# AV matmuls of four heads gathered into one 512-column batch in a sparse-attention layer on eight cores

## The chip, the cores and the metric
One Trainium2 chip, all 8 cores, each running the same program on its own data. A time is device microseconds of the slowest core. The cores don't talk to each other. Core c works on batch c // 2 and on every second block of 128 queries of it (8 of 16 blocks, 1024 query rows).

## The reference, cut to what matters
Input is x of 4 x 2048 x 4096, float32, 32 query heads and 8 KV heads of dimension 128. One post-norm layer: attention, residual, layer norm, a gated low-rank expert block, residual, layer norm.

```python
q = rope(x @ wq.T); k = rope(x @ wk.T); v = x @ wv.T      # 32, 8, 8 heads of 128
scores = q @ k.T / sqrt(128)                              # k, v repeated for 4 query heads each
chunk_max = scores (causal) -> max over chunks of 16 keys
chunk_mask = the 8 chunks with the largest chunk_max, per query and head
allowed = causal & (chunk_mask | key < 128 | key > query - 128)
out = softmax(where(allowed, scores, NEG)) @ v
x = layernorm(x + out @ wo.T)
G = softmax over the top 16 of 64 gate scores x @ Wr.T, zero elsewhere
x = layernorm(x + 2 * sum_k G_k * (x @ A_k.T) @ B_k.T)
```

## The kernel before
The kernel is written by hand, engine by engine, with semaphores; instructions of an engine run in the order of the code. Stages, with a barrier between them: K and V projections and rotary (L116 to L209), Q projection (L211 to L268), attention (L270 to L495), output projection (L497 to L536), residual and layer norm (L538 on), the expert block, and residual and layer norm once more. K, V, Q stay in SBUF as Kfm, Vtm, Qfm.

**The attention stage** runs over 8 units (i = 0 to 7, one block of 128 queries each) and in a unit over 32 heads. Unit i has Nk = 256(i+1) keys, that is ntile = 2(i+1) tiles of 128 keys. For head h the order is:

- PE: scores into PSUM psS (L372), up to 512 keys a matmul, and the causal mask added over the last W = min(384, Nk) keys with an identity matmul (L381).
- PE: what is still due of head h-1, in `emit_pt_av`: for each group of up to 4 key tiles, a matmul of Ebuf (the exponentials) with the diagonal dgrz of 1/sum, which transposes and normalises them into ptr[j] (L318); ACT copies ptr[j] to PT as bf16 (L325); then AV: for every key tile a matmul with the V tile as weights and 128 columns of PT as moving data, accumulated in pso (L335).
- DVE, at the same time: chunk maxima Cm (L393, L396), the 8 largest (L401), the negated maximum ngm (L404), the threshold (L406), the 0/1 mask (L408, L410), the additive mask mnegb (L412), and tqb for the last W keys (L421).
- ACT: `emit_oevac` copies pso to ou (L346) once AV is done. In ACT's order it stands ahead of the mnT copy.
- PE: mnegb is transposed (L427), ACT copies it to mnT (L429), and PE adds it to psS, expanded to 16 keys a chunk by e16gb (L433; only for the nmid = Nk - W keys ahead of the last W, so not in unit 0), and tqb for the last W (L443).
- ACT: exponentials from psS to Ebuf with the sums in zparts (L453, L462). DVE: the sum, its reciprocal, its cast to bf16 (L472 to L477). GpSimd: the diagonal dgrz (L480).

Ebuf and PT exist once, dgrz and rzb twice. psS has 2048 columns: with up to 1024 keys (units 0 to 3) heads alternate between its halves, beyond that each head uses it from the start, so the next head's scores wait for the exponentials bank by bank (`bank_free`). The four heads 4k to 4k+3 share KV head k. At the end of a unit the last head's part of `emit_pt_av` and `emit_oevac` follows, then four transfers of ou to oscr, for which ACT waits.

Of the kernel before, what the change touches and what calls it, by code (L numbers as in the profile page):

```python
# [6 lines left out]
F32 = mybir.dt.float32  # L7
BF16 = mybir.dt.bfloat16
# [48 lines left out]
def build(p: P):  # L57
    nc = p.nc
# [32 lines left out]
    sync, gp, vec, sc, te = nc.sync, nc.gpsimd, nc.vector, nc.scalar, nc.tensor  # L91
# [16 lines left out]
    Vtm = sb("Vtm", [128, 16 * 1024], BF16)  # L108
# [17 lines left out]
    with contextlib.ExitStack() as s1:  # L126
# [15 lines left out]
        for pas in range(2):  # L142
            wT = wkT if pas == 0 else wvT
            for tt in range(4):
                with contextlib.ExitStack() as sp:
                    pk = [sp.enter_context(nc.psum_tensor(f"pk{pas}{tt}{j}", [128, 512], F32))
                          for j in range(8)]
                    for ch in range(32):
# [10 lines left out]
                        for kb in range(8):  # L159
                            ins = te.matmul(pk[kb][:], wkvt[b][:, kb * 128:(kb + 1) * 128], xbt[b][:],  # L160
                                            start=(ch == 0), stop=(ch == 31))
                        guard[b] = p.inc(ins, "ST")
                    if pas == 0:
# [3 lines left out]
                        for kb in range(8):  # L167
# [7 lines left out]
                                                           start=True, stop=True), "ST")  # L175
# [6 lines left out]
                            dst = Kfm[:, kb * S + tt * 512: kb * S + (tt + 1) * 512]  # L182
# [6 lines left out]
                if pas == 1:  # L189
                    with contextlib.ExitStack() as sp:  # L190
                        trp = [sp.enter_context(nc.psum_tensor(f"trv{tt}{j}", [128, 1024], BF16))
                               for j in range(2)]
                        for tb in range(4):
                            j = tb % 2
# [3 lines left out]
                            for vb in range(8):  # L198
                                ins = te.transpose(trp[j][:, vb * 128:(vb + 1) * 128],
                                                   vstage[:, vb * 512 + tb * 128: vb * 512 + (tb + 1) * 128],  # L200
                                                   identb[:])
                            tv = p.inc(ins, "ST")
                            p.w(sc, "ST", tv)
                            dst = Vtm[:, (tt * 4 + tb) * 1024: (tt * 4 + tb + 1) * 1024]
# [4 lines left out]
    with contextlib.ExitStack() as s1:  # L209
# [13 lines left out]
        with contextlib.ExitStack() as sp:  # L223
            pq = [sp.enter_context(nc.psum_tensor(f"pq{j}", [128, 512], F32)) for j in range(8)]
            for g in range(8):
                for ch in range(32):
# [9 lines left out]
                    for ob in range(4):  # L236
                        for hf in range(2):
                            ins = te.matmul(pq[ob * 2 + hf][:], wqt[b][:, ob * 128:(ob + 1) * 128],  # L238
                                            xot[b][:, hf * 512:(hf + 1) * 512],
                                            start=(ch == 0), stop=(ch == 31))  # L240
                    guard[b] = p.inc(ins, "ST")
                rot_done = {0: 0, 1: 0}
                for ob in range(4):
                    h = g * 4 + ob
# [11 lines left out]
                                                   start=True, stop=True), "ST")  # L256
                    for hf in range(2):
# [8 lines left out]
                        dst = Qfm[:, h * OWN + hf * 512: h * OWN + (hf + 1) * 512]  # L266
# [3 lines left out]
    with contextlib.ExitStack() as s2:  # L270
        sb2 = lambda n, sh, dt: s2.enter_context(nc.sbuf_tensor(n, sh, dt))
        Ebuf = sb2("Ebuf", [128, 2048], BF16)
        PT = sb2("PT", [128, 2048], BF16)
        Cm = sb2("Cm", [128, 128], F32)
        t8 = sb2("t8", [128, 8], F32)
        thr = sb2("thr", [128, 1], F32)
# [10 lines left out]
        ou = sb2("ou", [128, NH * 128], BF16)  # L287
        p.w(vec, "SV")
        p.inc(vec.memset(mnegb[:], 0.0), "SV")
        with contextlib.ExitStack() as sp:  # L290
            psS = sp.enter_context(nc.psum_tensor("psS", [128, 2048], F32))
            ptr = [sp.enter_context(nc.psum_tensor(f"ptr{j}", [128, 512], F32)) for j in range(2)]
            ptrM = sp.enter_context(nc.psum_tensor("ptrM", [128, 128], BF16))
            pso = sp.enter_context(nc.psum_tensor("pso", [128, 128], F32))
            bank_free = [("SV", 0)] * 4
            trg = {0: ("SV", 0), 1: ("SV", 0)}
            dg_guard = {0: 0, 1: 0}
# [3 lines left out]
            ss_oevac = 0  # L301
            t_av_prev = 0
            t_pt_last = 0

            def emit_pt_av(st):
                nonlocal t_av_prev, t_pt_last
                (i, h, ntile, ss_exp, sg_dg, kvh, hp) = st
                ngr = (ntile + 3) // 4
                ev = {}
                for g in range(ngr):  # L310
                    j = g % 2
                    nt = min(4, ntile - g * 4)
                    p.w(te, "SG", sg_dg)
                    gs, gv = trg[j]
                    p.w(te, gs, gv)
                    for t in range(nt):
                        kt = g * 4 + t
                        ins = te.matmul(ptr[j][:, t * 128:(t + 1) * 128],  # L318
                                        Ebuf[:, kt * 128:(kt + 1) * 128], dgrz[hp][:],
                                        start=True, stop=True)  # L320
                    tv = p.inc(ins, "ST")
                    p.w(sc, "ST", tv)
                    if g == 0:
                        p.w(sc, "ST", t_av_prev)
                    ev[g] = p.inc(sc.copy(PT[:, g * 512: g * 512 + nt * 128],  # L325
                                          ptr[j][:, 0:nt * 128]), "SS")
                    trg[j] = ("SS", ev[g])
                t_pt_last = p.cnt["ST"]
                dg_guard[hp] = t_pt_last
                for kt in range(ntile):  # L330
                    p.w(te, "SS", ev[kt // 4])
                    if kt == 0:
                        p.w(te, "SS", ss_oevac)
                    vsl = Vtm[:, kt * 1024 + kvh * 128: kt * 1024 + (kvh + 1) * 128]
                    ins = te.matmul(pso[:], vsl, PT[:, kt * 128:(kt + 1) * 128],  # L335
                                    start=(kt == 0), stop=(kt == ntile - 1))
                t_av = p.inc(ins, "ST")
                t_av_prev = t_av
                return (h, t_av)

            def emit_oevac(st):
                nonlocal ss_oevac
                (h, t_av) = st
                p.w(sc, "ST", t_av)
                p.w(sc, "SS")
                ss_oevac = p.inc(sc.copy(ou[:, h * 128:(h + 1) * 128], pso[:]), "SS")  # L346

            for i in range(NUNIT):
                Nk, W = _nk(i), _w(i)
# [3 lines left out]
                ntile = Nk // 128  # L353
# [567 lines left out]
```

How the kernel before makes its waits and increments, by code:

```python
    def inc(self, instr, name, k=1):  # L48
        instr.then_inc(self.sems[name], k)
        self.cnt[name] += k
        return self.cnt[name]
# [1 line left out]
    def w(self, eng, name, val=None):  # L53
        eng.wait_ge(self.sems[name], self.cnt[name] if val is None else val)
```

## Time and profile before

| | us |
|---|---|
| median of 2 runs | 6153.26 (6133.58 and 6172.94) |
| profiled execution | 6132.4 |
| its span on the slowest core (core 4) | 6130.9 |
| spans of the 8 cores | 6095.2 to 6130.9 |
| attention stage on core 4, from about 1727 to the last L335 | about 2485 |
| TensorE busy over the span | 3297.7 (54%) |
| VectorE busy over the span | 1578.4 (26%) |
| ScalarE busy over the span | 1174.1 (19%) |
| mean granted clock, die 0 and die 1 | 0.667 and 0.672 |

The page of the profile is made from one execution on the slowest core. It has the busy time of each engine, the span in 40 equal slices, the chain of work that ended last, and the costliest groups of instructions by line.
### The profile page before, as it was taken

To read this page: it belongs to the slowest core of one execution; us is meant where nothing else is said; L and a number is where in the kernel's file an instruction comes from. 1 tells how busy PE (TensorE), PEld (TensorE's weight loads), DVE (VectorE), ACT (ScalarE), POOL (GpSimd) and SP (SyncE) were. 2 spreads that over 40 slices of the span, in tenths; PEclk is the share of its full clock that TensorE was granted. 3 is DMA by queue.
4 is the path that set the end of the run, shared out by engine and by line. 5 is a ranking of instruction groups with operands and counts; after the bars stand their busy time and mean duration, and the time that the engine had idled before them with its cause. 6 is when DMAs were issued, how large, how long until landed. Compare 5 with 4: busy or idle time off the path is not lost.

```text
span 6130.9 us, 59399 instructions; the slowest of 8 cores (6095.2 to 6130.9 us)
## 1 busy us (share of the span) xinstructions
PE 3297.7 (54%) x14696; PEld 1456.1 (24%) x14944; DVE 1578.4 (26%) x3829; ACT 1174.1 (19%) x3020; POOL 834.7 (14%) x1700
## 2 busy tenths in 40 slices
PE   5656665665633444555566666666777511275300
PEld 1222221222211122222222333333233211132100
DVE  1120002112144333333333333331000133211223
ACT  0000000000012333334444444442000022100011
POOL 2323332332300000000000000001122100121000
PEclk8989888888855555555555555557888755587655
DMA  8888897786800000000000000004777634473333
GB/s 127 126 116 126 129 140 107 117 129 102 129 8 8 8 1 8 1 8 1 8 1 1 8 1 8 1 1 92 165 176 166 143 123 124 120 160 66 76 130 117
DMA packets 408701, 471.29 MB, mean 77 GB/s; under 512 B 168064, under 2 KB 284800, under 8 KB 404032
## 3 DMA queue, kind: packets, MB, share of 16 engines
q0 software_dynamic: 207360, 252.27, 28.5%
q1 hardware_dynamic: 201024, 215.19, 11.4%
q8 instruction: 149, 2.44, 0.2%
q14 instruction: 168, 1.38, 0.1%
HBM read 652.41 MB, written 67.11 MB: 117 GB/s over the span
## 4 chain that ended last, share of the span: by engine, by line
PE 30%; DMA 22%; DVE 15%; ACT 15%; issue 12%; POOL 2%; another core or an unknown queue 2%; SPq 2%; DVEq 1%; ACTq 1%; POOLq 0%; PEldq 0%
DMA wqt<-wqT 6%; ACT Ebuf L453 6%; PE pw L521 5%; PE pso L335 4%; PE pq L238 3%; DMA wkvt<-wkT 3%; ACT Ebuf L462 3%; PE ptr L318 3%; PE pk L160 3%; PE psS L433 3%; DMA wot<-woT 3%; DMA wkvt<-wvT 2%; PE pB L797 2%; PE psS L443 2%; ACT PT L325 2%
## 5 line engine op out<-in xcount | busy, mean ns | idle before, releaser
L160 PE MATMUL pk<-xbt,wkvt 128*128 128x512 bf16 x2006 | 499.2, 394 | 202.7 <-DMA wkvt<-wkT 85.4
L238 PE MATMUL pq<-xot,wqt 128*128 128x512 bf16 x2008 | 500.7, 395 | 191.8 <-DMA wqt<-wqT 158.1
L521 PE MATMUL pw<-oft,wot 128*128 128x512 bf16 x2007 | 470.1, 390 | 170.7 <-DMA oft<-oscr 123.1
L318 PE MATMUL ptr<-dgrz,Ebuf 128*128 128x128 bf16 x2304 | 310.5, 302 | 398.3 <-POOL dgrz L480 333.1
L372 PE MATMUL psS<-Kfm,Qfm 128*128 128x512 bf16 (+1 forms) x605 | 321.7, 551 | 286.6 <-ACT Ebuf L453 174.9
L325 ACT CAST PT<-ptr 128x512 bf16<-128x512 f32 (+1 forms) x640 | 322.5, 545 | 629.4 <-PE ptr L318 625.7
L480 POOL TENSOR_SCALAR_AFFINE_SELECT dgrz<-rzb 128x128 bf16<-128x128 bf16 x256 | 74.8, 292 | 2443.5 <-DVE rzb L477 2424.3
L335 PE MATMUL pso<-PT,Vtm 128*128 128x128 bf16 x2304 | 331.2, 273 | 101.2 <-ACT PT L325 100.8
L453 ACT ACTIVATE Ebuf<-psS,ngm 128x512 bf16<-128x512 f32 (+2 forms) x512 | 300.6, 587 | 443.9 <-PE psS L443 414.4
L462 ACT ACTIVATE Ebuf<-psS,ngm 128x128 bf16<-128x128 f32 (+2 forms) x352 | 170.1, 483 | 943.1 <-PE psS L372 912.3
L472 DVE TENSOR_REDUCE zz<-zparts 128x1 f32<-128x3 f32 (+4 forms) x256 | 40.0, 156 | 1153.7 <-ACT Ebuf L462 1153.7
L318 PEld LDWEIGHTS ptr<-dgrz,Ebuf 128*128 128x128 bf16 x2304 | 210.1, 131 | 519.6 <-issue 510.2
L160 PEld LDWEIGHTS pk<-xbt,wkvt 128*128 128x128 bf16 x2048 | 191.5, 100 | 509.5 <-issue 333.6
L238 PEld LDWEIGHTS pq<-xot,wqt 128*128 128x128 bf16 x2048 | 192.3, 100 | 502.2 <-issue 326.5
L521 PEld LDWEIGHTS pw<-oft,wot 128*128 128x128 bf16 x2048 | 198.4, 100 | 442.1 <-issue 234.9
L335 PEld LDWEIGHTS pso<-PT,Vtm 128*128 128x128 bf16 x2304 | 242.9, 109 | 190.9 <-issue 140.9
L393 DVE TENSOR_REDUCE Cm<-psS 128x8 f32<-128x128 f32 (+6 forms) x224 | 244.5, 1091 | 118.3 <-PE psS L381 108.4
L433 PE MATMUL psS<-e16gb,mnT 128*128 128x512 bf16 (+2 forms) x446 | 170.0, 480 | 146.3 <-ACT mnT L429 141.8
L230 POOL DMA_DIRECT2D xot<-xoT x256 | 135.3, 529 | 581.5 <-PE pq L238 560.1
L152 POOL DMA_DIRECT2D xbt<-xbT x256 | 135.5, 529 | 543.9 <-PE pk L160 505.6
L512 POOL DMA_DIRECT2D wot<-woT x256 | 135.1, 528 | 504.2 <-PE pw L521 450.9
L249 DVE CAST qbst<-pq 128x512 bf16<-128x512 f32 x32 | 22.1, 692 | 672.4 <-PE pq L238 567.5
(118 smaller groups left out, 3275.1 us busy)
## 6 DMA issues: line engine op xcount, KB each, us to landing
xot<-xoT POOLq DMA_DIRECT2D x256, 256.0 KB, 5.6
oft<-oscr SPq DMA_DIRECT2D x256, 256.0 KB, 4.5
xbt<-xbT POOLq DMA_DIRECT2D x256, 128.0 KB, 5.7
wkvt<-wkT POOLq DMA_DIRECT2D x128, 256.0 KB, 7.3
wkvt<-wvT POOLq DMA_DIRECT2D x128, 256.0 KB, 7.0
wqt<-wqT POOLq DMA_DIRECT2D x256, 128.0 KB, 6.8
wot<-woT POOLq DMA_DIRECT2D x256, 128.0 KB, 4.4
x1t<-x1Tscr SPq DMA_DIRECT2D x96, 256.0 KB, 3.7
```

The source lines that it names most:

```text
L152: p.inc(gp.dma_start(out=xbt[b][:], in_=xbT[ch * 128:(ch + 1) * 128, tt * 512:(tt + 1) * 512]), f"QA{b}", 16)
L160: ins = te.matmul(pk[kb][:], wkvt[b][:, kb * 128:(kb + 1) * 128], xbt[b][:], start=(ch == 0), stop=(ch == 31))
L238: ins = te.matmul(pq[ob * 2 + hf][:], wqt[b][:, ob * 128:(ob + 1) * 128], xot[b][:, hf * 512:(hf + 1) * 512], start=(ch == 0), stop=(ch == ...
L318: ins = te.matmul(ptr[j][:, t * 128:(t + 1) * 128], Ebuf[:, kt * 128:(kt + 1) * 128], dgrz[hp][:], start=True, stop=True)
L325: ev[g] = p.inc(sc.copy(PT[:, g * 512: g * 512 + nt * 128], ptr[j][:, 0:nt * 128]), "SS")
L335: ins = te.matmul(pso[:], vsl, PT[:, kt * 128:(kt + 1) * 128], start=(kt == 0), stop=(kt == ntile - 1))
L372: ins = te.matmul(psS[:, base + off: base + off + n], qsl, Kfm[:, kvh * S + off: kvh * S + off + n], start=True, stop=True)
L393: p.inc(vec.tensor_reduce(Cm[:, 0:ncmid], src, AX.X, ALU.max), "SV")
L433: ins = te.matmul(psS[:, base + off: base + off + n], mnT[:], e16gb[:, off:off + n], start=False, stop=True, skip_group_check=True)
L453: ssv = p.inc(sc.activation(Ebuf[:, off:off + n], psS[:, base + off: base + off + n], AF.Exp, bias=ngm[:, 0:1], accum_out=zparts[:, zcol:z ...
L462: ssv = p.inc(sc.activation(Ebuf[:, off:off + n], psS[:, base + off: base + off + n], AF.Exp, bias=ngm[:, 0:1], accum_out=zparts[:, zcol:z ...
L521: ins = te.matmul(pw[blk * 2 + hf][:], wot[b][:, blk * 128:(blk + 1) * 128], oft[b][:, hf * 512:(hf + 1) * 512], start=(ch == 0), stop=(ch ...
```

## The change
AV is no longer done for each head but once for the four heads of a KV group, since they share the V tiles. PT holds 16 key tiles x 512 columns: tile kt of head h goes to columns kt*512 + (h % 4)*128 on. PT grows from 2048 to 8192 bf16 elements a partition, pso from 128 to 512 float32. The transposes and the PT copies stay with each head, the copies now write runs of 128 elements at a distance of 512. At the head with h % 4 == 3, all PT copies are awaited, and AV is ntile matmuls of 512 columns; after it one ou copy of 512 columns takes the place of four of 128. Only the first copy of a group (h % 4 == 0, g == 0) waits for the previous AV. For the other three heads `emit_pt_av` returns None, and `emit_oevac` is not called.

```diff
-        PT = sb2("PT", [128, 2048], BF16)
+        PT = sb2("PT", [128, 16 * 512], BF16)
-            pso = sp.enter_context(nc.psum_tensor("pso", [128, 128], F32))
+            pso = sp.enter_context(nc.psum_tensor("pso", [128, 512], F32))
                 (i, h, ntile, ss_exp, sg_dg, kvh, hp) = st
+                hh = h % 4
                 ngr = (ntile + 3) // 4
-                ev = {}
...
-                    if g == 0:
+                    if hh == 0 and g == 0:
                         p.w(sc, "ST", t_av_prev)
-                    ev[g] = p.inc(sc.copy(PT[:, g * 512: g * 512 + nt * 128],
-                                          ptr[j][:, 0:nt * 128]), "SS")
-                    trg[j] = ("SS", ev[g])
+                    dst = PT[:].rearrange("q2 (kt s) -> q2 kt s", s=512)
+                    ev = p.inc(sc.copy(dst[:, g * 4: g * 4 + nt, hh * 128:(hh + 1) * 128],
+                                       ptr[j][:, 0:nt * 128].rearrange("q2 (t s) -> q2 t s", s=128)), "SS")
+                    trg[j] = ("SS", ev)
                 t_pt_last = p.cnt["ST"]
                 dg_guard[hp] = t_pt_last
-                for kt in range(ntile):
-                    p.w(te, "SS", ev[kt // 4])
-                    if kt == 0:
-                        p.w(te, "SS", ss_oevac)
-                    vsl = Vtm[:, kt * 1024 + kvh * 128: kt * 1024 + (kvh + 1) * 128]
-                    ins = te.matmul(pso[:], vsl, PT[:, kt * 128:(kt + 1) * 128],
-                                    start=(kt == 0), stop=(kt == ntile - 1))
-                t_av = p.inc(ins, "ST")
-                t_av_prev = t_av
-                return (h, t_av)
+                if hh == 3:
+                    ev_all = p.cnt["SS"]
+                    for kt in range(ntile):
+                        p.w(te, "SS", ev_all)
+                        if kt == 0:
+                            p.w(te, "SS", ss_oevac)
+                        vsl = Vtm[:, kt * 1024 + kvh * 128: kt * 1024 + (kvh + 1) * 128]
+                        ins = te.matmul(pso[:], vsl, PT[:, kt * 512:(kt + 1) * 512],
+                                        start=(kt == 0), stop=(kt == ntile - 1))
+                    t_av = p.inc(ins, "ST")
+                    t_av_prev = t_av
+                    return (h, t_av)
+                return None
...
-                ss_oevac = p.inc(sc.copy(ou[:, h * 128:(h + 1) * 128], pso[:]), "SS")
+                ss_oevac = p.inc(sc.copy(ou[:, (h - 3) * 128:(h + 1) * 128], pso[:]), "SS")
```

## Rows read from the trace of the kernel before

**Rows 1.** Windows, unit 7: stretch, length, busy us (instructions) by engine, PEclk, DMA
```profile
3806.00:4216.00 410.00, 262.87 (x1341) 134.40 (x1362) 145.40 (x375) 192.59 (x501) 9.36 (x32) 0.55 0.01 2
```

**Rows 2.** Chain of waits over unit 7 (3806 to 4206), shares by line
```profile
by line: ACT Ebuf L453 21.9%; issue 14.5%; PE pso L335 11.5%; PE ptr L318 10.0%; PE psS L433 9.1%; ACT Ebuf L462 5.3%; PE psS L372 4.5%; ACT PT L325 3.6%; PE psS L381 3.5%; PE psS L443 3.3%; DVE Cm L393 3.3%; ACT mnT L429 2.1%; PE ptrM L427
```

**Rows 3.** Timeline, one slot of unit 7: start us, us, engine, line, out<-in [idle <-releaser]
```profile
3859.11 0.29 POOL L480 TENSOR_SCALAR_AFFINE_SELECT dgrz<-rzb 128x128 bf16<-128x128 bf16 x1 [12.88 <-DVE rzb L477]
...
3861.79 1.08 ACT L325 CAST PT<-ptr 128x512 bf16<-128x512 f32 x2 [0.33 <-PE ptr L318]
...
3861.98 2.21 PE L335 MATMUL pso<-PT,Vtm 128*128 128x128 bf16 x16
...
3863.77 0.23 DVE L412 TENSOR_SCALAR mnegb<-M 128x128 bf16<-128x128 f32 x1
...
3864.25 0.27 PE L427 MATMUL ptrM<-identb,mnegb 128*128 128x128 bf16 x1
3864.34 0.27 ACT L346 CAST ou<-pso 128x128 bf16<-128x128 f32 x1 [1.47 <-PE pso L335]
3864.61 0.27 ACT L429 COPY mnT<-ptrM 128x128 bf16<-128x128 bf16 x1
...
3865.02 1.55 PE L433 MATMUL psS<-e16gb,mnT 128*128 128x512 bf16 x4 [0.50 <-ACT mnT L429]
```

**Rows 4.** Timeline, one slot of unit 5
```profile
3202.81 0.29 POOL L480 TENSOR_SCALAR_AFFINE_SELECT dgrz<-rzb 128x128 bf16<-128x128 bf16 x1 [11.33 <-DVE rzb L477]
...
3205.20 1.70 PE L335 MATMUL pso<-PT,Vtm 128*128 128x128 bf16 x12
...
3205.49 0.58 ACT L325 CAST PT<-ptr 128x512 bf16<-128x512 f32 x1 [0.33 <-PE ptr L318]
3206.89 0.21 DVE L412 TENSOR_SCALAR mnegb<-M 128x96 bf16<-128x96 f32 x1
...
3207.35 0.27 PE L427 MATMUL ptrM<-identb,mnegb 128*128 128x128 bf16 x1 [0.46 <-ACT ou L346]
```

**Rows 5.** Line L427, what ended PE's idle time before it: us, times
```profile
  DVE mnegb L412: 46.9, 62
```

**Rows 6.** Timeline, one slot of unit 1
```profile
2006.08 0.29 POOL L480 TENSOR_SCALAR_AFFINE_SELECT dgrz<-rzb 128x128 bf16<-128x128 bf16 x1 [6.97 <-DVE rzb L477]
...
2007.36 0.58 ACT L325 CAST PT<-ptr 128x512 bf16<-128x512 f32 x1 [2.32 <-PE ptr L318]
...
2008.19 0.68 PE L335 MATMUL pso<-PT,Vtm 128*128 128x128 bf16 x4 [0.98 <-ACT PT L325]
...
2008.86 0.27 PE L427 MATMUL ptrM<-identb,mnegb 128*128 128x128 bf16 x1
```

**Rows 7.** Matmuls of 512 columns: timeline of unit 3, then windows on L521
```profile
2540.18 1.06 PE L372 MATMUL psS<-Kfm,Qfm 128*128 128x512 bf16 x2
...
4226.20:4230.70 4.50, 4.45 (x11) 1.61 (x12) 0.00 (x0) 0.00 (x0) 0.28 (x1) 0.50 0.13 21
4230.80:4239.00 8.20, 8.13 (x37) 3.52 (x36) 0.00 (x0) 0.00 (x0) 2.26 (x5) 1.00 0.83 178
```

**Rows 8.** Timeline, one slot of unit 0
```profile
1802.35 0.37 ACT L325 CAST PT<-ptr 128x256 bf16<-128x256 f32 x1 [2.10 <-PE ptr L318]
...
1804.15 0.37 PE L443 MATMUL psS<-tqb,identb 128*128 128x256 bf16 x1 [0.75 <-DVE tqb L421]
```

**Rows 9.** Timeline, the end of unit 5 and the first scores of unit 6
```profile
3387.02 0.58 ACT L325 CAST PT<-ptr 128x512 bf16<-128x512 f32 x1 [0.33 <-PE ptr L318]
3388.33 1.65 PE L372 MATMUL psS<-Kfm,Qfm 128*128 128x512 bf16 x4
```

**Rows 10.** A rise of the clock in unit 7: timeline of PE, and windows
```profile
4015.05 0.48 PE L381 MATMUL psS<-cnegB,identb 128*128 128x384 bf16 x1 [0.15 <-PE psS L372]
...
4021.08 0.86 PE L433 MATMUL psS<-e16gb,mnT 128*128 128x512 bf16 x4 [0.50 <-ACT mnT L429]
...
4019.10:4025.90 6.80, 3.16 (x17) 1.45 (x16) 1.21 (x5) 3.44 (x11) 0.00 (x0) 1.00 0.00 0
```

## Prediction
> **What bounds the kernel now.** I looked first at spans and clocks of the cores: all eight lie within 0.6% of each other, so one core's trace stands for all. The change touches only the attention stage, so I cut that into its eight units by windows. [rows 1] is its last unit: TensorE, VectorE and ScalarE are busy for 64%, 35% and 47% of it, so none is full, and the granted clock is 0.55 (in units 0 to 6 the same view has 0.50, TensorE at 1.2 GHz). A stage in which nothing is full is a chain of waits. The chain over unit 7 [rows 2] spreads over exponentials (L453), AV matmuls (L335), normalising transposes (L318) and masks (L433). By that view alone AV is 11.5% of the unit. But a chain names one engine even where two end together, so I read single heads by timeline.
>
> A slot here is the time from one L480 (the 1/sum diagonal of head h-1 is ready) to the next. In it PE does transposes and AV of head h-1, while DVE works on head h, down to the block mask L412. PE's next instruction in order is L427, the transpose of that mask, and after it come the mnT copy (L429), the mask matmuls (L433, L443), the exponentials and the next L480. So **L427's start decides the slot**, and there are two roads to it: AV on PE, L412 on DVE. In unit 7 [rows 3], counted from L480 at 3859.11: the last PT copies end 3.76 us in (3862.87), AV ends 5.08 in (3864.19), L412 ends 4.89 in (3864.00), L427 starts 5.14 in (3864.25). In unit 5 [rows 4] L412 ends at 3207.10 and L427 starts at 3207.35, though AV was over at 3206.90. Each time it is 0.25 us after L412. So DVE sets L427, and AV only just fits under it; the trace puts 46.9 us of PE's idle time before L427 down to L412, its largest releaser but issue [rows 5].
>
> **The change part by part.** For heads 0, 1, 2 of a KV group AV and its ou copy are gone. L427 still starts 0.25 us after L412, since DVE's chain is untouched: gain 0. The ou copy (0.27 us) ran beside L427, and the mnT copy began 0.09 us after L427's end (3864.52, then 3864.61), which the reply to another engine costs anyway: gain 0. From both sides: nothing is added, so not a loss; above, if half of the 0.25 us were AV's doing, 0.12 x 192 slots = 23 us would be gained. I take 0, since unit 5 shows the 0.25 with AV over.
>
> For head 3 there is the AV lump. It starts 0.25 us after the last PT copy, as AV does where it waits for its only copy (2007.94 to 2008.19, [rows 6]); before, AV began under the last copies. It then issues nt matmuls of 512 columns (nt = 2(i+1) for unit i). At 1.2 GHz the trace has such matmuls in [rows 7]: 11 start in 4.5 us, and two take 1.06 us, of which the last one's own latency is about 0.6. I take 0.427 (512 columns at 1.2 GHz). The weight loads (0.1 us each) hide under it. L427 stands behind all of them in PE's order, so it starts at last copy + 0.25 + 0.427 nt, if that is later than L412 + 0.25. In each slot, from its L480:
> unit 7: 3.76 + 0.25 + 6.83 = 10.84 against 5.14 now: +5.70
> unit 5: 3.26 + 0.25 + 5.12 = 8.63 against 4.54: +4.09
> unit 1: 1.86 + 0.25 + 1.71 = 3.82 against 2.78: +1.04
> unit 0 [rows 8]: copy over at 1802.72, lump at 1803.82, before L443 at 1804.15, which waits for L421: 0.
> Then, what is late next: the ou copy, now 512 wide (as L325 on the page: 0.585 us, two in 1.08), stands ahead of the mnT copy on ACT and waits for the lump's end. It begins some 0.33 us after L427's start (0.18 for the last matmul's tail, 0.15 for the reply, as 3864.19 to 3864.34) and holds ACT for 0.5: mnT begins 0.85 after L427's start instead of 0.36. That is +0.5 in units 1 to 7. So 1.54, 4.59 and 6.20 for units 1, 5 and 7, and on the straight line between neighbours 2.3, 3.07, 3.83 for units 2, 3, 4 and 5.4 for unit 6. The sum over one lump in each unit is 26.9 us.
>
> How many: eight lumps in a unit. Seven lie in slots; the eighth ends the unit, with no DVE chain beside it, but the next unit's scores (L372) stand behind it on PE. At the end of unit 5 [rows 9] L372 began at 3388.33; with the lump it is 3387.60 + 0.25 + 5.12 = 3392.97: +4.64, about the same price. **8 x 26.9 = 215 us if the clock stays at 1.2 GHz.** The oscr transfers behind the last ou copy run beside the next unit's scores and shift with them.
>
> PT copies: same elements and instruction, but the output is four runs of 128 elements at a distance of 512. No row has such an output. Below: 0 (a run is 256 bytes long). Above: four separate 128-wide copies, 4 x 0.27 = 1.08 against 0.585, +0.5 each. I take 0, nearest to the 512-wide copy that it remains. The wait of head 0's first copy for the previous lump is over long before, since a whole slot has passed.
>
> **The clock.** A lump is dense. What rows show [rows 10]: in unit 7 PE worked almost without a break from 4015.05, and the granted clock rose at 4019.1, 4 us later, stayed high for 6.8 us, and L433 x4 took 0.86 us instead of 1.55. After the stage L521 ran dense from 4226.25, and the clock rose at 4230.7, 4.5 us later; from then on there are 37 starts in 8.2 us, 0.22 us each [rows 7]. So I let a lump run 4.4 us at 1.2 GHz and the rest at 2.4. The Trainium skill (TensorE: Matmul & The Clock Gate, "What's actually happening") says that the throttled clock is the default and that activity releases it; the trace agrees, and it speaks for the change: with a release at each lump's first matmul the sum would be +79 us, without one +215. Unit 7: (6.83 - 4.4)/2 = 1.2, and 0.7 on L433: 1.9. Unit 5: 0.36 and about 0.5: 0.85. Unit 6: 1.4. Unit 4, whose lump is 4.27 us: 0.2. That is 4.35, x 8 = 35 us back. From both sides: 0, and 136 by rival (b).
>
> **Sum.** +215 - 35 = +180 us on the profiled execution's 6132.4: 6312 us, +2.9%. The two times shown have a median of 6153.3, 21 above the profiled one, and are 39 apart; the range has to carry that.
>
> **The rivals.**
> (a) The clock gives nothing back, lumps run at 1.2 GHz to the end. For it: a granted clock of 0.50 nearly everywhere. Against: both rises above. 6132 + 215 = 6347. It is the upper part of my own case.
> (b) The clock is at 2.4 GHz from each lump's first matmul and through the masks behind it. 70 tiles (units 1 to 7) x 0.205 = 14.3 saved, masks 2.7 (0.7 in unit 7, less with fewer matmuls): 26.9 - 17.0 = 9.9, x 8 = 79: 6211, within 2%. For it: unit 7's rise, which held for 6.8 us. Against: PE idles beside the exponentials, and the clock was back at 0.50 after those 6.8 us. The skill's rule named above, taken at its fastest, is this way.
> (c) Not slower: AV is on the path in every slot, as the chain's 11.5% would have it. Then three slots of four lose their AV, at about 0.13 us a tile 2304 x 3/4 x 0.13 = 225, and 192 ou copies of 0.27 = 52: 6312 - 277 = 6035, 1.6% faster. It decides only where AV's end lies more than 0.25 us behind L412's; in unit 7 it lies 0.19 behind, in unit 5 it lies before it.
> (d) The strided copies cost 0.5 us more each. With 1, 1, 2, 2, 3, 3, 4, 4 copies a head in units 0 to 7 the lumps start later by 20 x 0.5 x 8 = 80, and in units 6 and 7 ACT reaches the mnT copy about 0.4 late in the other 48 slots, 19: 6411.
>
> **How the numbers follow.** Mine, with (a) as its edge, 0.78 (own range 6260 to 6370); (b) and what lies towards it 0.12; (c) 0.05; (d) 0.05. The predicted time is that of mine, 6312. Leaving out (c), (d) and half of (b), 0.16 in all, and adding the 21 us of the median above gives 6235 to 6385. A measurement of this kernel can tell about 2% from no change, which is 6276 by the median. Slower by more than that: mine less its lowest edge, and (d): 0.81. Within: (b), that edge and most of (c): 0.16. Faster: 0.03.
>
> **What would show it.** The attention stage is longer by 180 us and all else as before. In slots without a lump L427 is still 0.25 us after L412 and a slot of unit 7 still takes 13.1 us; in unit 7's lump slots L427 is 4 to 6 us later, and PE frees it. L335 x576 starts every 0.43 us in units 1 to 4, partly every 0.22 in units 5 to 7, where the granted clock is above before. L325 takes 0.585. Wrong in size: L325 longer (d), or a granted clock above 0.8 in unit 7 (b). Wrong in kind: slots without a lump shorter by 1 us or more (c).

## The result and the profile after

The changed kernel takes 6324.4 us (median), the kernel before 6161.5 over the runs made beside it. The ratio is 1.0276, with a 95% interval of 1.0227 to 1.0326: slower by 2.8%, against the 2.9% forecast. (The ratio leaves out the runs in which the cores of one die ran longer at a lower clock, so it is not exactly the quotient of the two medians.) Its profiled execution has a span of 6331.8 us on core 1. Between the two traces I compare core 1 with core 1, since the cores differ by up to 1%; unless another core is named, numbers of both are from it (the rows ahead of the prediction are core 4's, where the stage has the same length within 1 us).

The attention stage, from the first score matmul to the last ou copy, grew from 2489.5 us to 2660.3, by 170.8. The forecast was 180. The lines of the page that answer to the AV matmuls, the PT copies and the mask's transpose (line, engine, operation, count | busy, mean ns | idle time before, releaser):

```profile
L326 ACT CAST PT<-ptr 128x512 bf16<-128x512 f32 (+1 forms) x640 | 322.8, 545 | 618.7 <-PE ptr L318 614.8
...
L338 PE MATMUL pso<-PT,Vtm 128*128 128x512 bf16 x576 | 230.6, 575 | 57.0 <-ACT PT L326 57.0
L431 PE MATMUL ptrM<-identb,mnegb 128*128 128x128 bf16 x224 | 58.9, 263 | 338.3 <-DVE mnegb L416 338.3
```

The PT copies with their runs of 128 elements at a distance of 512 are as long as before (545 ns in the mean in both pages). PE's busy time in AV fell from 331 to 231 us, and the kernel became slower: the busy share does not tell what is on the road. L431 is the old L427. Its idle time behind DVE's mask is 338 us now, against 48.3 (46.9 on core 4, [rows 5]): in slots without AV, PE stands idle and waits for DVE.

Here are two neighbouring slots of unit 7 in the timeline, the first without a lump, the second with one (start us, us, engine, line):

```profile
4098.55 0.29 POOL L484 TENSOR_SCALAR_AFFINE_SELECT dgrz<-rzb 128x128 bf16<-128x128 bf16 x1 [13.07 <-DVE rzb L481]
...
4103.02 0.23 DVE L416 TENSOR_SCALAR mnegb<-M 128x128 bf16<-128x128 f32 x1
...
4103.49 0.27 PE L431 MATMUL ptrM<-identb,mnegb 128*128 128x128 bf16 x1 [1.93 <-DVE mnegb L416]
...
4104.26 1.55 PE L437 MATMUL psS<-e16gb,mnT 128*128 128x512 bf16 x4 [0.50 <-ACT mnT L433]
...
4111.52 0.29 POOL L484 TENSOR_SCALAR_AFFINE_SELECT dgrz<-rzb 128x128 bf16<-128x128 bf16 x1 [12.68 <-DVE rzb L481]
...
4114.15 1.07 ACT L326 CAST PT<-ptr 128x512 bf16<-128x512 f32 x2 [0.33 <-PE ptr L318]
...
4115.47 4.98 PE L338 MATMUL pso<-PT,Vtm 128*128 128x512 bf16 x16 [0.93 <-ACT PT L326]
...
4116.19 0.23 DVE L416 TENSOR_SCALAR mnegb<-M 128x128 bf16<-128x128 f32 x1
...
4120.29 0.22 PE L431 MATMUL ptrM<-identb,mnegb 128*128 128x128 bf16 x1
4120.60 0.59 ACT L350 CAST ou<-pso 128x512 bf16<-128x512 f32 x1 [5.38 <-PE ptrM L431]
4121.09 0.27 ACT L433 COPY mnT<-ptrM 128x128 bf16<-128x128 bf16 x1
...
4121.50 0.86 PE L437 MATMUL psS<-e16gb,mnT 128*128 128x512 bf16 x4 [0.99 <-ACT mnT L433]
...
4127.93 0.29 POOL L484 TENSOR_SCALAR_AFFINE_SELECT dgrz<-rzb 128x128 bf16<-128x128 bf16 x1 [16.11 <-DVE rzb L481]
```

In the first slot the mask is ready at 4103.25 and its transpose starts 0.24 us later, as in [rows 3] and [rows 4]; taking AV away gained nothing. In the second the mask is ready at 4116.42, 4.90 us into the slot, but the transpose starts at 4120.29, behind 16 wide matmuls. The slot lasts 16.41 us instead of 12.97. The lump itself took 4.98 us where 16 at 0.427 would be 6.83: the clock rose in it. This is one of the cheaper lumps of the unit; here is how all come out.

Mean length of a slot (L480 to L480, L484 to L484), after less before, us, worked out from all slots of core 1, with what the prediction had:

| unit | slots without a lump (24) | slots with a lump (7) | forecast, with the clock's share |
|---|---|---|---|
| 0 | 0.02 | 0.03 | 0 |
| 1 | -0.06 | 1.40 | 1.54 |
| 2 | -0.05 | 2.09 | 2.3 |
| 3 | 0.02 | 2.74 | 3.07 |
| 4 | 0.01 | 2.81 | 3.63 |
| 5 | -0.05 | 3.06 | 3.74 |
| 6 | -0.10 | 4.09 | 4.0 |
| 7 | 0.46 | 3.85 | 4.3 |

Lump slots make 7 x 20.07 = 140 us of the 171, the other slots 24 x 0.25 = 6, and the units' ends the remaining 25. In unit 7 the split between the two columns depends on which slots of the kernel before had a stretch at the higher clock: on core 4 it is 0.32 and 4.23. Against the mean of all the unit's slots before, 12.88 us on core 1, it is 0.35 and 4.26.

The granted clock by unit, units 2, 5 and 7 of the changed kernel (stretch, length, busy us by engine, PEclk, DMA):

```profile
2166.00:2451.00 285.00, 120.24 (x494) 50.96 (x494) 102.02 (x386) 94.51 (x296) 9.35 (x32) 0.53 0.02 4
...
3129.00:3523.00 394.00, 208.70 (x774) 77.77 (x773) 130.52 (x384) 152.22 (x394) 9.28 (x33) 0.56 0.01 3
...
3957.60:4408.00 450.40, 257.99 (x977) 98.06 (x976) 144.79 (x372) 188.61 (x477) 9.35 (x32) 0.56 0.00 1
```

Before, units 0 to 6 had 0.50. In unit 7 the mean did not rise: it was 0.56 on core 1 before as well.

### The profile page after: what moved, and what is told of

Same layout as the page of the kernel before. It is cut to its first block, busy times and chain, and to the rows that moved or that the text cites. A ratio compares the mean times of both kernels' runs of the same rounds, so it can differ in the third digit from the quotient of the medians.

```text
span 6331.8 us, 53503 instructions; the slowest of 8 cores (6262.5 to 6331.8 us)
## 1 busy us (share of the span) xinstructions
PE 3315.3 (52%) x13216; PEld 1316.8 (21%) x13216; DVE 1577.3 (25%) x3829; ACT 1145.0 (18%) x2828; POOL 834.9 (13%) x1700
## 4 chain that ended last, share of the span: by engine, by line
PE 30%; DMA 21%; DVE 20%; ACT 13%; issue 12%; SPq 2%; POOL 1%; DVEq 1%; ACTq 0%; POOLq 0%; PEldq 0%
ACT Ebuf L457 6%; DMA wqt<-wqT 6%; PE pw L525 5%; PE pk L160 4%; PE pq L238 4%; PE pso L338 4%; PE psS L437 3%; DVE Cm L397 3%; ACT Ebuf L466 3%; DMA wkvt<-wkT 3%; DMA wot<-woT 3%; DMA wkvt<-wvT 3%; PE pB L801 2%; PE psS L447 2%; DVE Cm L400 2%
## 5 line engine op out<-in xcount | busy, mean ns | idle before, releaser
L160 PE MATMUL pk<-xbt,wkvt 128*128 128x512 bf16 x2048 | 550.0, 427 | 156.0 <-DMA wkvt<-wkT 64.5
L238 PE MATMUL pq<-xot,wqt 128*128 128x512 bf16 x2048 | 531.6, 415 | 179.0 <-DMA wqt<-wqT 138.0
L484 POOL TENSOR_SCALAR_AFFINE_SELECT dgrz<-rzb 128x128 bf16<-128x128 bf16 x256 | 74.8, 292 | 2610.1 <-DVE rzb L481 2590.3
L476 DVE TENSOR_REDUCE zz<-zparts 128x1 f32<-128x3 f32 (+4 forms) x256 | 40.0, 156 | 1307.6 <-ACT Ebuf L466 1307.6
L160 PEld LDWEIGHTS pk<-xbt,wkvt 128*128 128x128 bf16 x2048 | 206.5, 106 | 498.1 <-issue 412.9
L437 PE MATMUL psS<-e16gb,mnT 128*128 128x512 bf16 (+2 forms) x512 | 186.7, 475 | 147.4 <-ACT mnT L433 147.4
L338 PE MATMUL pso<-PT,Vtm 128*128 128x512 bf16 x576 | 230.6, 575 | 57.0 <-ACT PT L326 57.0
L431 PE MATMUL ptrM<-identb,mnegb 128*128 128x128 bf16 x224 | 58.9, 263 | 338.3 <-DVE mnegb L416 338.3
L580 PE MATMUL p4b<-identb,slb 128*128 128x128 bf16 x256 | 30.3, 307 | 316.4 <-DMA bufAb<-x1scr 313.2
```

What stands on the lines that cost most here:

```text
L338: ins = te.matmul(pso[:], vsl, PT[:, kt * 512:(kt + 1) * 512], start=(kt == 0), stop=(kt == ntile - 1))
L437: ins = te.matmul(psS[:, base + off: base + off + n], mnT[:], e16gb[:, off:off + n], start=False, stop=True, skip_group_check=True)
```

## The experiments

My theory: what decides is which of PE and DVE reaches the mask's transpose last. Before, DVE did, with AV just under it. The lump puts PE last in one slot of four by nearly its whole length, and the other three had nothing to give. The rivals: the wide ou copy, AV as such (c), the clock (a and b). Each ratio below is to the kernel before, run beside it on the same chip; the changed kernel's is 1.028. The changed kernel itself was not run again beside them.

**1. AV per head, one ou copy.** In the kernel before:
```diff
-                    ins = te.matmul(pso[:], vsl, PT[:, kt * 128:(kt + 1) * 128],
+                    ins = te.matmul(pso[:, (h % 4) * 128:(h % 4 + 1) * 128], vsl, PT[:, kt * 128:(kt + 1) * 128],
-                return (h, t_av)
+                return (h, t_av) if h % 4 == 3 else None
```

> The kernel before, with one part of the change alone: pso is 512 wide and one ou copy of 512 columns stands for four heads, but AV stays with each head, 128 columns at a time, as before. My theory: the loss comes from the lump of wide AV matmuls ahead of L427, so without it the time is that of the kernel before, ratio 0.995 to 1.005. Rival: the wide ou copy ahead of the mnT copy carries the loss (at most 64 copies x 0.5 us = 32 us): ratio 1.005. Rival c of the prediction, the 192 ou copies were on the path: up to 50 us faster, ratio 0.992.

Measured: 0.9987 (0.9953 to 1.0021). The ou copies carry neither a gain nor a loss that can be measured; both rivals' ratios, 1.005 and 0.992, lie outside the interval. The trace still shows the term that I had given the wide copy. Unit 1, a slot with it:
```profile
1953.48 0.26 PE L427 MATMUL ptrM<-identb,mnegb 128*128 128x128 bf16 x1
1953.64 0.59 ACT L346 CAST ou<-pso 128x512 bf16<-128x512 f32 x1 [1.08 <-PE pso L335]
1954.12 0.27 ACT L429 COPY mnT<-ptrM 128x128 bf16<-128x128 bf16 x1
```
The mnT copy starts 0.64 us after the transpose instead of 0.35; behind the lump, where the ou copy starts later still, it is 0.80 (4120.29 to 4121.09 above).

**2. Each wide matmul waits for its own PT copy.** In the changed kernel:
```diff
-                        p.w(te, "SS", ev_all)
+                        p.w(te, "SS", ev_g[kt // 4])      # ev_g[g] = ev, kept at each copy
```

> The changed kernel, but each wide AV matmul waits only for the PT copy of its own four tiles instead of for all of them. My theory: a lump is paid from its start, so it gets cheaper by its earlier start. In the slots of the kernel before AV starts 2.87, 2.73, 2.38, 2.28, 2.13, 2.11 us in (units 7 to 2), in the changed one 3.95, 3.9, 3.5, 3.1, 2.55, 2.33: 1.08 + 1.17 + 1.1 + 0.8 + 0.4 + 0.2 = 4.8 us, x 8 = 38 us at most, less where the clock's rise moves too. 6324 - 35 = 6290, ratio to the kernel before 1.022 (the changed kernel 1.028). Rival, the lump's end is set by something other than its start, as the clock: no gain, 1.028.

Measured: 1.0183 (1.0138 to 1.0229), 0.9 points better than the changed kernel. A slot of unit 7, from L486 at 4014.15:
```profile
4016.78 1.07 ACT L327 CAST PT<-ptr 128x512 bf16<-128x512 f32 x2 [0.33 <-PE ptr L319]
4016.97 4.57 PE L340 MATMUL pso<-PT,Vtm 128*128 128x512 bf16 x16
```
That is 57 us where I had 35. The stage is shorter by 52 to 59 us on each of the eight cores, so the difference is real, though the intervals of the two ratios touch and this one still holds my 1.022. The mean over unit 7's lump slots (core 5) tells what I had missed: 17.14 us before the edit, 14.88 with it, 2.26 less. The lump starts 2.82 us into the slot instead of 3.95, which is the 1.1 us of my theory, and the loss does go by the start. But from its start to the mask's transpose it takes 4.4 us instead of 5.6: the granted clock rises 1.7 to 2.3 us into the lump, where in the changed kernel it rises 2.8 to 5.5 us into it (core 1, unit 7). That half of unit 7's gain I had not in the sum. The edit also takes away the pause of 0.93 us between transposes and AV (the L338 row above). That the pause is what held the rise back is not shown: in unit 5, where the pause goes too, six of seven rises come 6.7 to 7.0 us into the slot, where five of seven came at 6.3 to 6.7 before the edit, and the lumps have less of the higher clock (0.56 us in the mean against 0.74).

**3. Two heads instead of four.** The changed kernel with hh = h % 2, PT and pso of 256 columns a tile, AV and ou copy at hh == 1:
```diff
-                if hh == 3:
+                if hh == 1:
...
-                        ins = te.matmul(pso[:], vsl, PT[:, kt * 512:(kt + 1) * 512],
+                        ins = te.matmul(pso[:], vsl, PT[:, kt * 256:(kt + 1) * 256],
```

> The changed kernel with AV gathered over two heads instead of four: 256 columns, 16 lumps of half the length in a unit. My theory prices a lump by what of it sticks out behind the mask: last copy + 0.25 + 0.213 nt less L427's start now, from the changed kernel's slots 2.28, 2.07, 1.51, 1.13, 0.87, 0.54, 0.12 us in units 7 to 1, and 0.25 each for the 256-wide ou copy ahead of the mnT copy: 10.3 us over a lump in each unit, x 16 = 164 us, less some 10 for the clock, which rises less behind such short lumps: ratio 1.025, about as slow as four heads. Rival, the cost goes by the size of the longest stretch on PE: half of it, ratio 1.014. Rival, AV's work is what counts and half is hidden: 1.00.

Measured: 1.0229 (1.0176 to 1.0281), with my 1.025 in the interval and both rivals outside it. Halving the lump leaves most of the loss, because the part that stuck out of it is met twice as often. In unit 7 a lump is 16 matmuls in 3.57 us:
```profile
4020.93 3.57 PE L338 MATMUL pso<-PT,Vtm 128*128 128x256 bf16 x16 [0.93 <-ACT PT L326]
```
From L484 at 4016.98 the transpose starts at 4024.30, 7.32 us in, 2.2 later than before; I had 2.28.

**4. The lump behind the masks.** In the changed kernel `emit_pt_av` only says what is due, and the same loop of wide matmuls stands after the mask matmuls; the ou copy stands after the exponentials:
```diff
                     t_mask = p.inc(ins, "ST")
+                    if pend_o is not None:
+                        pend_o = emit_av(pend_o)
```

> The changed kernel with the whole lump moved: it stands behind the mask matmuls of the next head (L447 in the changed kernel), beside the exponentials, instead of ahead of the mask's transpose; its ou copy stands behind the exponentials. The lump at a unit's end stays. My theory: only what outlasts the exponentials is paid, and the next scores behind it: about 1.7, 1.4, 1.8, 2.0, 1.5, 1.0, 0.6 us in units 7 to 1 (with the clock's share taken off in units 5 to 7), 10 us a lump over the units, x 7 = 70, and 24 for the eight lumps at the units' ends: 6154 + 94 = 6248, ratio 1.015. Rival, a lump costs the same wherever it stands (PE is the bound): ratio 1.028.

Measured: 1.0152 (1.0095 to 1.0209), as forecast, and the rival's 1.028 is outside the interval. The same matmuls in the same lump, elsewhere in PE's order, cost half as much. So it is the place and not the work. A part of the gain belongs to the ou copy, which moved too: at the +0.44 us that it cost ahead of the mnT copy in unit 7's lump slots, 49 such slots in units 1 to 7 make about 22 us by my estimate. The rest is where it was expected, in unit 7:
```profile
4068.14 5.58 PE L343 MATMUL pso<-PT,Vtm 128*128 128x512 bf16 x16
...
4073.43 0.29 POOL L489 TENSOR_SCALAR_AFFINE_SELECT dgrz<-rzb 128x128 bf16<-128x128 bf16 x1 [12.87 <-DVE rzb L486]
4073.56 1.03 PE L379 MATMUL psS<-Kfm,Qfm 128*128 128x512 bf16 x3
...
4079.89 0.27 PE L431 MATMUL ptrM<-identb,mnegb 128*128 128x128 bf16 x1 [2.79 <-DVE mnegb L419]
```
The lump outlasts the exponentials, the next head's scores (L379) come after it, when the diagonal (L489) is already there, and DVE can start on them only then: the transpose is 6.46 us into that slot instead of 5.15.

**5 and 6. A shorter DVE chain, in the kernel before and in the changed one.** The same edit in both:
```diff
-                    p.inc(vec.tensor_scalar(ngm[:], t8[:, 0:1], -1.0, None, ALU.mult), "SV")
-                    ...  # thr = min of t8; M01 = Cm >= thr; M01[:, 0:8] = 1; mnegb = (M01 - 1) * 1e30
+                    p.inc(vec.tensor_scalar(mnegb[:, 0:nch], Cm[:, 0:nch], t8[:, 7:8], -1e30,
+                                            ALU.is_lt, ALU.mult), "SV")
+                    p.w(vec, "SV")
+                    p.inc(vec.memset(mnegb[:, 0:8], 0.0), "SV")
...
+                    sv_ngm = p.inc(vec.tensor_scalar(ngm[:], t8[:, 0:1], -1.0, None, ALU.mult), "SV")  # after tqb
```

> The kernel before with a shorter DVE chain down to the block mask: the eighth largest is read from the sorted top 8, and the mask is one instruction (less-than, times -1e30) and a memset of the first 8 chunks; the negated maximum comes after tqb. The mask is ready 0.9 us earlier in a slot. My theory: in the kernel before AV ends with the mask, so most of the 0.9 us is lost behind AV: L427 gains 0.3 us in units 1 to 3, 0.4 in units 4 and 5, 0.15 in 6, 0.3 in 7, 0.9 in unit 0: about 3 us over the units, x 31 = 90 us, ratio 0.985. Rival, AV is not near the path: all 256 slots gain 0.9, 220 us, ratio 0.964. Rival c of the prediction, AV alone sets L427: ratio 1.00.

> The changed kernel with the same shorter DVE chain. My theory: the 184 slots without a lump have nothing on PE ahead of L427 (its L431), so they gain the whole 0.9 us, less where the last PT copy limits it; lump slots gain nothing. 184 x 0.85 = 156 us: 6324 - 156 = 6168, ratio 1.003 to the kernel before. Rival, PE or ACT limits these slots as in the kernel before: gain 80 us, ratio 1.015.

Measured: 0.9888 (0.9812 to 0.9965) in the kernel before, 1.0033 (1.0001 to 1.0065) in the changed one. My 0.985 and 1.003 lie in the intervals, the rivals' 0.964, 1.00 and 1.015 do not. The edit is worth 1.1% in the one and 2.4% in the other. In the kernel before AV now comes last (unit 7, slot from L476 at 3912.96):
```profile
3915.84 2.02 PE L335 MATMUL pso<-PT,Vtm 128*128 128x128 bf16 x16
3916.51 0.29 DVE L404 TENSOR_SCALAR mnegb<-Cm,t 128x128 bf16<-128x128 f32 x1
3916.93 0.07 DVE L407 MEMSET mnegb<- 128x8 bf16 x1
...
3917.87 0.22 PE L423 MATMUL ptrM<-identb,mnegb 128*128 128x128 bf16 x1
```
The mask is complete at 3917.00, with the memset; the transpose starts 0.87 us later, at AV's end. This is the best evidence for the reading on which the prediction stood: before, AV was not on the road, but it lay right beside it. And with the short chain AV is on it: in number 6 the slots without a lump are 0.3 to 0.9 us shorter than the same slots of number 5 in units 1 to 7 (core 1). Even so the changed kernel stays 1.5% slower of the two, 1.0033 against 0.9888, since its lumps cost what they did. It also says what the chain's 11.5% for AV [rows 2] was: in the chain two roads of equal length look like one.

**7 and 8. Quarters beside the exponentials, without and with the shorter chain.** PT is held twice. Of a group's key tiles a quarter is done behind the mask matmuls of each of the next four heads; the last group of a unit keeps AV per head:
```diff
+                    cuts = [ntile * q // 4 for q in range(5)] if kvh < 6 else [0, ntile]
+                    for q in range(len(cuts) - 1):
+                        due.append((h, kvh, cuts[q], cuts[q + 1], ntile, ev_all))
...
                     t_mask = p.inc(ins, "ST")
+                    if due:
+                        pend_o = emit_part()
```

> The changed kernel with PT held twice and the lump cut in four: a quarter of the key tiles behind the mask matmuls of each of the next four heads. The last but one KV group of a unit is one piece there, and the last group does AV per head as before, with one ou copy. My theory: quarters of up to 4 wide matmuls (1.7 us) lie beside the exponentials and cost nothing; what is left is the one undivided lump a unit, 10 us over the units: ratio 1.002. Rival, wide AV matmuls cost what PE works: 1.01 or more. Rival, PE relieved in each slot makes it faster than before: 0.99.

> Both: quarters beside the exponentials, and the shorter DVE chain. My theory: with AV off the road to L427 the shorter chain is worth its whole 0.9 us in the slots of the first seven groups: 224 x 0.88 = 197 us, and 0.3 in the last group's 32: 9 us. 6154 + 10 - 206 = 5958, ratio 0.968, faster than both kernels and than the kernel before with the shorter chain alone (0.985). Rival, something else comes next on that road (the last PT copies on ACT ahead of the mnT copy in units 6 and 7, 3.7 us in): about 0.975.

Measured: 0.9978 (0.9940 to 1.0016) and 0.964 (0.9589 to 0.969). Without the shorter chain, moving AV out of the way (all but one undivided lump and the last group of each unit) is worth nothing that can be measured: the road is DVE's. Both rivals of number 7, 1.01 and 0.99, lie outside its interval, but so does, just, my own 1.002: the kernel came out 0.4 points better than I had it, for a reason that stays open. In number 8 the interval holds my 0.968 and not the rival's 0.975. Mask chain and AV moved together are worth 3.6%, more than the 1.1% of the shorter chain alone. Unit 7, in number 8:
```profile
3704.76 0.29 DVE L431 TENSOR_SCALAR mnegb<-Cm,t 128x128 bf16<-128x128 f32 x1
3705.18 0.07 DVE L434 MEMSET mnegb<- 128x8 bf16 x1
...
3705.50 0.27 PE L447 MATMUL ptrM<-identb,mnegb 128*128 128x128 bf16 x1 [1.26 <-DVE mnegb L434]
...
3708.23 1.91 PE L361 MATMUL pso<-PT,Vtm 128*128 128x512 bf16 x4
3708.64 0.69 ACT L475 ACTIVATE Ebuf<-psS,ngm 128x512 bf16<-128x512 f32 x1 [2.52 <-PE psS L463]
```
The transpose waits for DVE alone, and the four wide matmuls start just ahead of the first exponential and end (3710.14) before the third starts (3710.39). The slot from L505 at 3701.21 to 3713.54 is 12.33 us.

**9. Every lump twice.** In the changed kernel, the second pass overwriting the first:
```diff
-                    for kt in range(ntile):
+                    for kt in [k for _ in range(2) for k in range(ntile)]:
```

> The changed kernel with every lump issued twice: the same ntile wide AV matmuls, then once more from the start, so 576 more matmuls of 512 columns, all ahead of the mask's transpose. The second pass overwrites the first, the result is unchanged. My theory, with a clock that rises some 4.4 us into a dense stretch: the second pass of units 4 to 7 runs at 2.4 GHz (0.22 a matmul), that of units 2 and 3 partly, those of units 0 and 1 at 1.2 GHz: 3.5, 3.1, 2.6, 2.2, 2.2, 2.2, 1.7, 0.6 us from unit 7 down, 18.1 x 8 = 145 us on the changed kernel: ratio 1.051. Rival a, the clock gives nothing back in a lump: 72 x 8 x 0.427 = 246 us: ratio 1.068. Rival b, 2.4 GHz from the start: 127 us and the changed kernel's own lumps explained by something else: 1.048.

Measured: 1.0488 (1.0451 to 1.0525), 2.1 points or about 131 us above the changed kernel; 246 us, a lump wholly at 1.2 GHz, is excluded. A lump of unit 7, then its transpose and masks:
```profile
4179.74 9.32 PE L338 MATMUL pso<-PT,Vtm 128*128 128x512 bf16 x32 [0.93 <-ACT PT L326]
4188.89 0.22 PE L431 MATMUL ptrM<-identb,mnegb 128*128 128x128 bf16 x1
4190.10 0.86 PE L437 MATMUL psS<-e16gb,mnT 128*128 128x512 bf16 x4 [0.99 <-ACT mnT L433]
```
32 matmuls from 4179.74 to the transpose, 9.15 us, are between 13.7 at 1.2 GHz and 7.0 at 0.22 each. By the start of the transpose (core 4 in both traces, means) the second pass costs 0.40 us a matmul in units 1 and 2, 0.33 and 0.30 in units 3 and 4, and 0.19 to 0.25 in units 5 to 7. The ratio lies at rival b's 1.048 rather than at my 1.051, and the interval holds both; but the 0.40 of units 1 and 2 speaks against a lump that is at 2.4 GHz from the start.

**10. One step less on the DVE chain.** Number 8 with the mask written from chunk 8 on and no memset (the first 8 chunks are zero from the start of the stage):
```diff
-                    p.inc(vec.tensor_scalar(mnegb[:, 0:nch], Cm[:, 0:nch], t8[:, 7:8], -1e30,
+                    p.inc(vec.tensor_scalar(mnegb[:, 8:nch], Cm[:, 8:nch], t8[:, 7:8], -1e30,
```

> The kernel with quarters beside the exponentials and the shorter DVE chain, one more step off that chain: the mask is written from chunk 8 on only, and the memset of the first 8 chunks (zero since the start) is dropped. My theory: in the 224 slots of the first seven groups the chain is still what L427 waits for, so one step of about 0.25 us less is worth 224 x 0.25 = 56 us on a ratio of 0.964: 0.955. Rival, PE's transposes and the PT copies are next on that road in units 6 and 7 (their copies end 3.7 us in, the mask 3.8 with the memset 0.2 later): 0.959. Rival, no gain: 0.964.

Measured: 0.959 (0.9547 to 0.9633), 5941 us against 6198 beside it: the fastest here, and faster than both kernels. The step against number 8 is 0.5 points; the interval doesn't tell my 0.955 from the rival's 0.959. The traces help: against number 8 the slots of the first seven groups are 0.21 to 0.23 us shorter in units 0 to 4 and in unit 6, 0.14 in unit 7 and 0.04 in unit 5 (core 1), 41 us in all where I had 56. So the step was a little smaller than 0.25 us, and it did pay in unit 6, where the rival had the copies next on the road. Over the stage the first and the last diagonal are 2228 us apart, before 2477:
```profile
L503 POOL TENSOR_SCALAR_AFFINE_SELECT dgrz<-rzb x256: 287/292/293, 1749.2 to 3976.9; 128x128 bf16<-128x128 bf16 x128
```

## Why the prediction was right

The time (6324 against 6312), the sign and the mechanism held. That the size came so close is in part luck: two errors about the clock, below, pulled in opposite directions. By its own steps:

- **L427's start decides the slot, and DVE sets it.** Shown by the slots without a lump, by the equal time of number 7, and by 5 and 6. Unit 6, which the prediction did not read slot by slot, is an exception by a hair: there the mask was ready 4.43 us in, AV ended at 4.71 and the transpose started at 4.73; without AV it starts at 4.67.
- **Heads 0, 1, 2: gain 0.** Held in units 0 to 6 (-0.10 to +0.02 us a slot). In unit 7 these slots got longer, by 0.46 us (0.32 on core 4), which the prediction did not have. The clock accounts for it. In the kernel before, 13 of the 31 slots of unit 7 on core 1 have a stretch granted 2.4 GHz; they take 12.36 us in the mean, L433 x4 0.86. The other 18 take 13.26, L433 x4 1.54. In the changed kernel none of the 24 slots without a lump has such a stretch, L437 x4 takes 1.55 as in the slot shown above, and they take 13.23: what they were at 1.2 GHz before. Against the mean of all slots before that is 24 x 0.35, some 8 us (11 by the table's 0.46). No run holds the clock fixed to isolate it.
- **Start of the lump, 0.25 us after the last copy.** Held: 3.95 us into a slot of unit 7 against 4.01. What the wait costs I had too low: number 2 wins 57 us without it, a third of the whole loss. By the lump slots of core 1, about two thirds of that are the earlier start and one third, nearly all in units 6 and 7, is the clock's earlier rise.
- **0.427 us a matmul, paid in full behind the mask.** Held at 1.2 GHz: in unit 1 L431 starts 3.72 us into the slot against 3.82. Number 3 tested the formula at another size, number 4 the same lump at another place.
- **The ou copy ahead of the mnT copy, +0.5 us.** Measured +0.44: 0.79 us instead of 0.35 in unit 7's lump slots, and seen alone in number 1.
- **The clock gives back 35 us.** Mis-sized: too small in units 3 to 5, about right in 6 and 7. I had let the clock rise at a fixed 4.4 us into a lump. In the trace it rises anywhere from 2.8 to 6.0 us into the lumps of units 4 to 7, even between lumps of one unit that do the same work (2.8 to 5.5 in unit 7, core 1). In unit 4, where I had given it 0.2 us, the slot came out 1.0 below the price at 1.2 GHz (2.81 against 3.83), in unit 5 1.5 instead of 0.85. In unit 7, against the mean of all slots before, it gave 1.9, as forecast. Over the units the lump slots lie 6.5 us below the price, x 8 = 52 us instead of 35 (not all of it the clock: unit 1's 0.14 comes without any stretch at 2.4 GHz); the 8 us that unit 7's other slots lost go against that. 215 - 52 + 8 is the 171 by which the stage grew, in place of 180.
- **Eight lumps in a unit, the last at the same price.** The units' ends come to 25 us; a forecast lump in each unit, with the clock's share off, is 26.9 - 4.35 = 22.6.
- **PT copies cost nothing more.** Held: 545 ns in the mean in both pages; rival (d) falls.
- **Rivals.** (a) is excluded by number 9 and by the lump of 4.98 us. (b) would have been 6211, and number 9's 0.40 us a matmul in units 1 and 2 speaks against it. (c) is excluded by the slots without a lump and by numbers 1 and 7. Numbers 5 and 6 show how near its mechanism was: with a mask 0.9 us earlier AV is on the road, though its result, a faster kernel, still does not follow, since the lumps cost more than the other slots gain.

## What to carry to other kernels

Gathering small matmuls into wide ones saves work on PE, but an engine in order makes everything behind the batch wait for all of it; put the batch, cut in pieces, where that engine waits for another anyway. Before work is taken off an engine, look in single turns of the loop for the instruction at which the roads meet and which of them comes last, since the chain of waits names only one of two that end together. Two roads of equal length have to be shortened together: here moving AV gave nothing measurable, shortening the DVE chain 1.1%, both 3.6%.

## What the runs showed of the hardware that was not expected

- Taking matmuls out of slots can slow the matmuls that stay: unit 7's slots without AV ran their masks at 1.2 GHz throughout (1.55 us instead of 0.86 where the clock had been up), and grew by 0.32 to 0.46 us in the mean. The Trainium skill (TensorE: Matmul & The Clock Gate, "What's actually happening") has the clock follow PE's recent activity; these slots agree.
- The granted clock does not rise at a fixed distance from the start of a dense stretch: 2.8 to 5.5 us into the lumps of unit 7 in the changed kernel, 1.7 to 2.3 in number 2, whose lumps start 1.1 us sooner and behind no pause of 0.93 us. Those lumps take 4.4 us instead of 5.6. In unit 5 the same edit gave the lumps less of the higher clock, 0.56 us in the mean against 0.74, so what moves the rise stays open.
- An ACT copy from PSUM whose output is four runs of 256 bytes at a distance of 1 KB is as fast as one with a contiguous output: 588 ns in the mean over the 512 copies of 512 columns in both kernels.
